# The last expert layer's rows are added to the output by indirect DMA, and the router's softmax moves behind the ranking

## The edit

In layer 1 `x_dram` is the output itself, which is 769 rows long now (row 0 and the last 256 rows take what belongs to no node; the host returns rows 1 to 512). The copy of `x` goes there, all passes add their rows there, and the last pass's rows too: ScalarE and VectorE weigh half of the columns each into `y_last`, and GpSimd sends them after the pass before has landed. The reload, the 0/1 matmuls, the adds and the stores of layer 1 are gone. In both layers the two highest are taken from the logits, the exponentials and weights are worked out behind the places and the first one-hot matrix, the first pass's slot rows come after its gather in another PSUM bank, and fewer filler matmuls (`keep_busy`) stand ahead of the place matmuls. In layer 0 the branch on `n` comes at step 5 of the last planned pass rather than after step 7. The diff, cut:

```diff
@@ -166,6 +166,7 @@
         HALF = 256
         back_hi = view(r_mid, 2, 2 * D, F16, "p (s d) -> p s d", s=2)
         back_lo = view(r_mid, 4, 2 * D, F16, "p (s d) -> p s d", s=2)
+        y_last = view(r_mid, 2, 2 * D, F32, "p (s d) -> p s d", s=2)
         xn_hi = view(r_mid, 8, T * D, F16, "p (t d) -> p t d", t=T)
         xn_lo = view(r_mid, 12, T * D, F16, "p (t d) -> p t d", t=T)
 
...
@@ -274,12 +271,14 @@
         vacant = sb("vacant", [P, 2], F32)
         back_node = sb("back_node", [P, 2], F32)
         back_share = sb("back_share", [P, 2], F32)
...
+        last_i = sb("last_i", [P, 2], U32)
         spare_i = sb("spare_i", [P, 2], I32)
         spare_row = sb("spare_row", [P, 2], F32)
         rows_i = sb("rows_i", [P, PASSES + 2, 2], U32)
...
         list_i = [sb(f"list_i{f}", [1, 24], I32) for f in range(2)]
-        x_dram = [nc.dram_tensor(f"x_dram{f}", [N + 1 + 2 * P, D], F32, kind="Internal").ap() for f in range(2)]
+        x_dram = [nc.dram_tensor("x_dram0", [N + 1 + 2 * P, D], F32, kind="Internal").ap(), out]
 
         pb = [ctx.enter_context(nc.psum_tensor(f"pb{i}", [P, 512], F32)) for i in range(8)]
...
@@ -373,9 +374,9 @@
         bhi_ready = sem("bhi_ready")
...
 
         ex = []
+        FORK = 5
 
         class Expert:
...
@@ -387,6 +388,7 @@
                 self.plan = PLAN[f]
                 self.base = len(self.plan)
                 self.chunks = self.base * J
+                self.branch_at = FORK if f == 0 else J
...
@@ -558,9 +560,9 @@
             return u.to_broadcast(shape)
 
 
-        def slot_bank(s, n):
-
-            return pb[7][0:n, 504 + 4 * s:508 + 4 * s]
+        def slot_bank(s, n, first=False):
+
+            return pb[4 if first else 7][0:n, 504 + 4 * s:508 + 4 * s]
...
@@ -681,9 +683,9 @@
                     load_matrix(1)
 
                 with sp.If(n < 1):
-                    sp.wait_ge(x.y_free, x.base)
-                    reload()
                     if f == 0:
+                        sp.wait_ge(x.y_free, x.base)
+                        reload()
                         next_matrices(x.chunks)
...
@@ -722,10 +724,7 @@
             for e in range(1, ex[1].base):
                 load_pass(ex[1], e)
             more_experts(1)
-            for t in range(T):
-                sp.wait_ge(x_added, T + t + 1)
-                sp.dma_start(out[t * P:(t + 1) * P, :], x_sb[:, t, :]).then_inc(out_done, 16)
-            sp.wait_ge(out_done, 16 * T)
+            sp.wait_ge(x_kept[1], ex[1].x_store)
...
@@ -800,8 +799,7 @@
                     nc.gpsimd.tensor_copy(bias_q[f][:, c:c + 1, :], bias[f][:, bass.ds(w, 1), :]).then_inc(ranked, 1)
                     nc.gpsimd.tensor_copy(room[:, bass.ds(w, 1)], rooms[:, f, q:q + 1]).then_inc(ranked, 1)
 
-            def send_back(f, e):
-
+            def rows_of(f, e):
 
                 x = ex[f]
                 pool.wait_ge(x.slots_ready, e + 1)
@@ -814,6 +812,11 @@
                 pool.wait_ge(x.rows_ready, 4 * e + 3)
                 nc.gpsimd.tensor_copy(rows_i[:, e, :], vacant[:, :]).then_inc(x.rows_ready, 1)
                 pool.wait_ge(x.rows_ready, 4 * e + 4)
+
+            def send_rows(f, e):
+
+
+                x = ex[f]
                 pool.wait_ge(x.y_act, e + 1)
                 pool.wait_ge(x.y_dve, x.tails(e))
                 if e == 0:
@@ -824,18 +827,60 @@
                 pool.wait_ge(x.y_sent, x.sent(e))
                 nc.gpsimd.memset(settled[:, f, 1 + e:2 + e], 0.0).then_inc(x.y_free, 1)
 
+            def last_rows_of():
+
+                pool.wait_ge(back_tab, 3)
+                nc.gpsimd.tensor_scalar(vacant[:, :], last_slots[:, :], 0.0, None, ALU.is_equal).then_inc(rank_step, 1)
+                pool.wait_ge(rank_step, 6 + 2 * NE + 1)
+                nc.gpsimd.tensor_tensor(vacant[:, :], vacant[:, :], spare_row[:, :], ALU.mult).then_inc(rank_step, 1)
+                pool.wait_ge(rank_step, 6 + 2 * NE + 2)
+                nc.gpsimd.tensor_tensor(vacant[:, :], vacant[:, :], last_slots[:, :], ALU.add).then_inc(rank_step, 1)
+                pool.wait_ge(rank_step, 6 + 2 * NE + 3)
+                nc.gpsimd.tensor_copy(last_i[:, :], vacant[:, :]).then_inc(rank_step, 1)
+                pool.wait_ge(rank_step, 6 + 2 * NE + 4)
+
+            def send_last(rows, tiles):
+
+
+                pool.wait_ge(last_weighed, 2)
+                for s, n in tiles:
+                    pool.indirect_dma_start(out, bass.IndirectOffsetOnAxis(ap=rows[0:n, s:s + 1], axis=0),
+                                            y_last[0:n, s, :], None, compute_op=ALU.add).then_inc(last_sent, 16)
+                pool.wait_ge(last_sent, 16 * len(tiles))
+
             def send_all(f):
                 x = ex[f]
                 nc.gpsimd.memset(settled[:, f, 0:1], 0.0).then_inc(x.y_free, 1)
                 follow_order(f)
-                for e in range(x.base - 1):
-                    send_back(f, e)
-                n = count_more(f, pool)
-                with pool.If(n > 0):
+                for e in range(x.base - 2):
+                    rows_of(f, e)
+                    send_rows(f, e)
+                rows_of(f, x.base - 2)
+
+                def more_sends():
                     for i in range(MORE):
                         with pool.If(n > i):
-                            send_back(f, x.base - 1 + i)
+                            if f == 0 or i > 0:
+                                rows_of(f, x.base - 1 + i)
+                            send_rows(f, x.base - 1 + i)
                         nc.gpsimd.memset(settled[:, f, 1 + PASSES + i:2 + PASSES + i], 0.0)
+
+                if f == 0:
+                    send_rows(0, x.base - 2)
+                    n = count_more(0, pool)
+                    with pool.If(n > 0):
+                        more_sends()
+                else:
+                    rows_of(1, x.base - 1)
+                    n = count_more(1, pool)
+                    with pool.If(n < 1):
+                        send_rows(1, x.base - 2)
+                        send_last(rows_i[:, x.base - 1, :], x.tiles(x.base - 1))
+                    with pool.Else():
+                        send_rows(1, x.base - 2)
+                        more_sends()
+                        last_rows_of()
+                        send_last(last_i, x.tiles(None))
 
...
@@ -1061,10 +1106,11 @@
             def experts(f):
                 x = ex[f]
                 gathered_hi(x, 0, 0)
+                end = x.base - 1
                 for e in range(x.base):
                     if x.final(e):
                         n = count_more(f, act)
-                    for j in range(J):
+                    for j in range(x.branch_at if x.final(e) else J):
                         expert_step(x, e, j, e % 2, e == 0)
...
@@ -1075,20 +1121,42 @@
                     act_hi(x, last * J + (J - 1), J - 1, False, x.width(last))
                     turn_in(x, last)
                     act.wait_ge(x.y_psum, last + 1)
-                    act.wait_ge(back_tab, 2 * f + 1)
+                    if f == 1:
+                        act.wait_ge(x.slots_ready, last + 1)
+                        s, m, a, b, y = back_parts(x, last)[0]
+                        nc.scalar.activation(y_last[0:m, s, a:b], pb[y][0:m, a:b], ACT.Identity,
+                                             scale=at_slot(last, s, m)).then_inc(last_weighed, 1)
+                        return
+                    act.wait_ge(back_tab, 1)
                     for s, m, a, b, y in back_parts(x, last):
...
-                with act.If(n < 1):
-                    finish(x.base - 1)
-                with act.Else():
+                def planned_end():
+                    for j in range(x.branch_at, J):
+                        expert_step(x, end, j, end % 2)
+                    finish(end)
+
+                def more_end():
+                    for j in range(x.branch_at, J):
+                        expert_step(x, end, j, end % 2)
                     act.wait_ge(more_ready[f], 1)
...
+
+                if f == 0:
+                    with act.If(n > 0):
+                        more_end()
+                    with act.Else():
+                        planned_end()
+                else:
+                    with act.If(n < 1):
+                        planned_end()
+                    with act.Else():
+                        more_end()
                 return n + (x.base - 1)
...
@@ -1492,22 +1560,24 @@
                 for t in range(T):
                     (ch.add if t < T - 1 else ch.link)(V.max_index(top_i[:, t, :], top[:, t, :], vals[:, t, :]))
                 ch.link(V.tensor_copy(top_f[:, :, :], top_i[:, :, :]))
-                if f == 0:
-                    V.tensor_tensor(rsum[:, :], top[:, :, 1], top[:, :, 0], ALU.subtract).then_inc(rt_logit, 1)
-                    dve.wait_ge(rt_exp, 1)
-                    ch.link(V.tensor_scalar(rsum[:, :], tw[:, :, 1], 1.0, None, ALU.add))
-                    ch.link(V.reciprocal(tw[:, :, 0], rsum[:, :]))
```

(153 more changed lines are left out.)

20 lines of the change are left out of this document (9 added, 11 removed).

## What the kernel has to compute

```python
def _L0_ffn_ref(...):
    logits = x @ router_w + router_b
    top_w, sel = jax.lax.top_k(logits, TOP_K)
    top_w = jax.nn.softmax(top_w, axis=-1)
    tok_w = jnp.zeros((T, E), x.dtype).at[jnp.arange(T)[:, None], sel].add(top_w)
    ...                       # per expert: gate, up, quick_gelu, down; times tok_w, summed
def _L1_ffn_ref(...):
    logits = xf @ Wr.T + br
    probs = jax.nn.softmax(logits, axis=-1)
    top2_prob, top2_idx = jax.lax.top_k(probs, 2)
    comb = jnp.zeros((n, e), x.dtype).at[jnp.arange(n)[:, None], top2_idx].add(top2_prob)
    h = jax.nn.gelu(jnp.einsum('nd,edh->enh', xf, W1) + b1[:, None, :], approximate=False)
    o = jnp.einsum('enh,ehd->end', h, W2) + b2[:, None, :]
    y = jnp.einsum('ne,end->nd', comb, o)

x = x + _L0_gnn_ref(_layernorm(x), ...)
x = x + _L0_ffn_ref(_layernorm(x)[None], ...)[0]
x = x + _L1_gnn_ref(_layernorm(x), ...)
x = x + _L1_ffn_ref(_layernorm(x)[None], ...)[0]
```

## The kernel as it stood

| | before |
|---|---|
| time, median of 3 runs | 658.58 us (656.38 to 662.12) |
| profiled execution: time, span | 656.86 us, 655.0 us |
| TensorE matmul busy | 594.3 us (91%) |
| VectorE busy | 513.1 us (78%) |
| ScalarE busy | 336.6 us (51%) |
| GpSimd busy | 112.6 us (17%) |
| mean DMA rate | 174 GB/s |
| mean granted TensorE clock | 0.975 of full |

### One profiled run, no edit

How to read it: one execution, slowest core, us unless ns; L and a number is a source line. 1 busy time by engine, 2 the same in 40 slices (tenths; PEclk the granted TensorE clock), 3 DMA queues, 4 the chain that set the end, 5 groups by cost and what they waited for, 6 DMA issues and landing times.

```text
span 655.0 us, 19993 instructions
## 1 busy us (share of the span) xinstructions
PE 594.3 (91%) x7713; PEld 467.5 (71%) x7713; DVE 513.1 (78%) x1187; ACT 336.6 (51%) x628; POOL 112.6 (17%) x209
## 2 busy tenths in 40 slices
PE   6999999999779989989996699999988999999982
PEld 3647999974469989989995344444446898899981
DVE  5698999967799999998893695355666988979782
ACT  3552000013358887898875342123033978879780
POOL 2000000001050024333141100000003043324241
PEclk8999999999899998999999899999998999999997
DMA  9903000000769899999814940000024796969835
GB/s 294 341 1 131 3 3 4 2 4 3 258 271 327 315 335 320 328 329 306 292 20 91 392 153 0 1 0 1 2 96 154 244 351 190 369 176 360 235 116 153
DMA packets 34601, 114.12 MB, mean 174 GB/s; under 512 B 5056, under 2 KB 5648, under 8 KB 34368
## 3 DMA queue, kind: packets, MB, share of 16 engines
q1 hardware_dynamic: 29616, 107.20, 45.1%
q0 software_dynamic: 2528, 4.26, 4.4%
q10 hardware_dynamic: 2352, 1.23, 0.8%
HBM read 104.22 MB, written 8.45 MB: 172 GB/s over the span
## 4 chain that ended last, share of the span: by engine, by line
PE 65%; DVE 15%; issue 8%; ACT 7%; DMA 3%; POOL 1%; SPq 1%; POOLq 0%; ACTq 0%; DVEq 0%
PE pb L1871 12%; PE pb L1873 11%; PE pb L1872 11%; PE pb L2001 9%; DVE r_split L1192 6%; PE pb L2139 4%; ACT r_split L885 3%; PE pb L2172 2%; PE pb L2174 2%; PE pb L2173 2%; PE pb L1995 2%; PE pb L1994 2%; PE pb L1891 2%; DMA r_stage<-in_chunks 1%; DVE r_work L1680 1%
## 5 line engine op out<-in xcount | busy, mean ns | idle before, releaser
L1192 DVE SCALAR_TENSOR_TENSOR r_split<-r_stage,r_split 128x1024 f16<-128x1024 f32 (+1 forms) x104 | 142.5, 1384 | 17.2 <-ACT r_split L885 16.3
L1871 PE MATMUL pb<-r_work,r_split 128*128 128x144 f16 (+9 forms) x800 | 143.8, 224 | 11.0 <-DVE r_work L1693 4.6
L1873 PE MATMUL pb<-r_work,r_split 128*128 128x144 f16 (+9 forms) x800 | 143.9, 224 | 0.0
L1872 PE MATMUL pb<-r_work,r_split 128*128 128x144 f16 (+9 forms) x800 | 143.9, 224 | 0.0
L885 ACT ACTIVATE r_split<-r_stage 128x1024 f16<-128x1024 f32 (+1 forms) x104 | 121.9, 1188 | 14.9 <-PE pb L2174 12.6
L2172 PE MATMUL pb<-r_work,r_split 128*128 128x64 f16 (+9 forms) x544 | 98.5, 223 | 5.6 <-DVE r_work L1643 2.3
L2173 PE MATMUL pb<-r_work,r_split 128*128 128x64 f16 (+9 forms) x544 | 98.5, 223 | 0.0
L2174 PE MATMUL pb<-r_work,r_split 128*128 128x64 f16 (+9 forms) x544 | 98.5, 223 | 0.0
L1871 PEld LDWEIGHTS pb<-r_work,r_split 128*128 128x128 f16 x800 | 78.2, 99 | 15.0 <-ACT r_split L885 9.2
L2001 PE MATMUL pb<-r_work 128*128 128x256 f16 x512 | 84.4, 274 | 0.0
L1994 PE MATMUL pb<-r_work 128*128 128x64 f16 x512 | 83.9, 193 | 0.1
(11 more groups left out here) (304 smaller groups left out, 1236.1 us busy)
## 6 DMA issues: line engine op xcount, KB each, us to landing
r_stage<-in_chunks SPq DMA_DIRECT2D x72, 512.0 KB, 5.6
r_stage<-in_chunks SPq DMA_DIRECT2D x32, 768.0 KB, 5.6
r_gnn<-in_chunks SPq DMA_DIRECT2D x32, 768.0 KB, 6.5
r_gnn<-in_cheb_lin SPq DMA_DIRECT2D x3, 1024.0 KB, 8.9
x_dram<-x_sb SPq DMA_DIRECT2D x12, 256.0 KB, 6.5
r_split<-in_cheb_lin SPq DMA_DIRECT2D x3, 1024.0 KB, 14.8
x_sb<-x_dram SPq DMA_DIRECT2D x8, 256.0 KB, 5.3
x_sb<-in_x SPq DMA_DIRECT2D x4, 256.0 KB, 3.4
```

The lines of the kernel that those rows point to most:

```text
L1192: V.scalar_tensor_tensor(x.lo(g), x.stage(g), W_SCALE, x.hi(g), ALU.mult, ALU.subtract)\
L1871: MM(o, sh, mh, start=start, stop=False)
L1872: MM(o, sh, ml, start=False, stop=False)
L1873: return MM(o, sl, mh, start=False, stop=stop)
```

## Forecast, written ahead of the run

It took layer 1's end and both routing stages, where VectorE's small operations hold TensorE up, as the bound: 7 us, 1.8 us and 1.3 us, branch nothing, about 10 us off 658.6, so 648.5 us, between 644 and 653.5.

## Timing with the edit

Faster: a run takes 0.72% less time than it did.

The changed kernel took 653.55 us (median of 11 runs, 650.68 to 654.17) against 656.97 us (11 runs) of the kernel before. The ratio is 0.9928 with a 95% interval of 0.991 to 0.9947, so 3.5 to 5.9 us less, some 4.7 us by the ratio (the two medians differ by 3.4 us). The profiled execution spans 652.3 us, 2.7 us less than that of before.

The account below looks back on a forecast made before the run.

Parts of the forecast that it names:

- the class that was given 0.13: The outcome that the changed kernel's time lies within 1% of the kernel before, chance 0.13.
- The end: End of layer 1: dropping the reload of x, last add and store for one more issue and landing saves 7 us.
- one more issue and landing: End of layer 1: GpSimd sends the last pass's rows, 1.4 to 1.6 us to issue and 2.4 us to land.
- the close: End of layer 1: after the last landing near 647.6 us only some closing work follows, to 648 us.
- the landing of the pass before the last: End of layer 1: last issue 1.36 us from 639.63, then 2.42 us until the rows have landed at 643.4.
- The branch: Layer 0: the branch on n moved to step 5 of the last planned pass, counted as nothing.
- its strongest way to be slower: Both layers: few filler matmuls and layer 0's new jump make TensorE lose clock or await code, 15 us, giving 663; slower 0.04.
- The routing: Both routing stages: VectorE's small operations leave the path, 1.3 us net in layer 0 and 1.8 us net in layer 1.
- The forecast's two terms for layer 1: Layer 1's routing: some 2.8 us of operations leave the path; weights behind the first one-hot matrix give 1 us back.

## Review

### Why the forecast had the direction right and the size wrong

The forecast was 10 us less than the 658.6 us of the first three runs of the kernel before, at 648.5 us, within 644 to 653.5. The measured ratio, 0.9928, is 4.7 us less (3.5 to 5.9), and the median of 653.55 us lies just past the upper end of that range. The direction was right, the gain about half of what was forecast. More than 1% faster had been given 0.83; the measured 0.7% falls into the class that was given 0.13.

**The main cause of the measured gain is the shorter routing, not the new end.** The routing part alone, built into the kernel before, took 653.27 us, a ratio of 0.9928 (0.9896 to 0.996), as much as the whole change. The new end alone took 656.7 us, 0.997 (0.9944 to 0.9995), some 2 us. These intervals overlap a little; in the traces' stages the routing gains 4.6 us and the end 2.6 us in the means. The product of the two ratios is 0.990. The whole change is at 0.9928, and the earlier branch in layer 0, which is in neither of the two parts, takes 1.4 us back in the traces.

**The end, forecast 7 us, was the step that failed most.** From the first issue of the rows of the pass before the last to the end of the span it was 17.31 us in the kernel before and 16.31 us with the routing part alone; with the new end it is 14.03, 14.31 and 14.34 us in three traces. That is 2.6 us less in the mean. The forecast was 10.3 us for this stretch: the first landing after 5.7 us, one more issue and landing of 4.1 us, and 0.4 us to close. The issue and landing came out at 4.2 us, as forecast. Two other terms were mis-sized.

The larger one is the close. The span did not end 0.4 us after the last landing, as it did behind SyncE's store, but 2.9 us after it. In these 2.9 us GpSimd first jumps over the code of the other branch and then runs its closing `DRAIN`, 2.19 us long. The kernel before has the same instruction, 2.11 us long, but it was over at 646.5 us, while SyncE was still reloading `x`; the forecast made GpSimd the last engine and allowed 0.4 us for its close. With nothing for GpSimd to jump over, 2.5 us were left, 2.12 us of them the `DRAIN`. With SyncE waiting for the last landing and GpSimd going to its end at once, the `DRAIN` began early but lasted until 1.1 us behind the landing, 1.4 us were left, and the stretch took 12.71 us. Why it lasted 5.05 us there stays open.

The other term is the landing of the pass before the last: from its first issue 5.74 and 5.85 us with the old end, 6.64 to 7.03 us in five traces with the new one. Its cause was not tried and stays open.

**The branch, counted as nothing, costs 1.4 us.** With the planned path in the Else at step 5, TensorE stands for 2.2 to 2.6 us with nothing to wait for, in all three traces with the early branch, and two steps that were 2.8 us apart are 5.1 to 5.5 us apart. Queues of instruction code move data at the time. With the branch put back the stall is gone and the time is 650.92 us, a ratio of 0.9881 (0.9837 to 0.9926). In the changed kernel's own trace the granted clock, 1.0 before, is also at 0.62 and then 0.52 for 4 us behind the stall, near the lower of TensorE's two levels (1.2 of 2.4 GHz); in the other two it stays at 1.0. The reload of x behind it hides a part of the stall: from step 3 to the layernorm it takes 25.2, 24.7 and 25.4 us in three traces with the early branch, 23.0 to 24.3 us in four without it, 1.4 us in the means. The forecast had named a stand of TensorE at the new jump, with its clock lost or code awaited, as its strongest way to be slower, but at both layers and with 15 us. The Trainium skill, Runtime: NRT & Kernel Launch, section Instruction fetch mechanics, says that a taken branch whose target lies outside the small window of loaded code has to wait for a DMA fetch of it; the trace agrees, with 2.3 us on TensorE and packets on an instruction queue that had none there before.

**The routing, forecast 1.3 us for layer 0 and 1.8 us for layer 1, was under-sized.** From the logits to the first expert step it is 12.6 and 13.0 us with the old order and 10.6 to 11.2 us with the new one in layer 0, 2.0 us less in the means; in layer 1 11.5 and 12.2 against 9.2 to 9.4 us, 2.6 us less. The forecast's two terms for layer 1 were nearly right: 2.8 us of operations off the path, and 1 us given back because the weights now stand ahead of the first casts of the gathered rows. The first one-hot matrix comes 3.2 us earlier in the means, and the first cast only 2.2 us earlier, as VectorE still has the weights and the expert order to do when the gather is over. The forecast did not have the 0.4 us gained between the first cast and the first step, which rest on two traces of the old order that differ by 0.7 us there. In layer 0 the one-hot matrix comes 2.5 us earlier and the first cast 2.0 us, so that all that was gained up to the cast is still there at the first step. A later suspicion, that layer 1 gives its gain back in the passes, fell too: with the routing alone TensorE's granted clock was low for longer in the second gather (0.50 to 0.75 for 8 us), but the passes take 136.62 us against 136.61. How much of the gain is the new order and how much the smaller number of filler matmuls was not tried apart.

The means add up to 2.0 + 2.6 + 2.6 - 1.4 = 5.8 us, at the far edge of the measured 3.5 to 5.9 us. The routing gained 1.5 us more than forecast and so hid a part of what the end and the branch missed; that was luck.

### What to carry to other kernels

When a chain at the end of a program is replaced, price its last step as the whole way to the end of the span, with the closing instructions of the engine that will then be last: here GpSimd's, some 2.1 us, had run beside the reload, and with the new end they stand behind the last landing (2.9 us to the end rather than 0.4 us). A branch moved to hide its jump has to be priced where it will stand: here it stopped TensorE in the middle of its work. Whether the planned path as the fall-through at the same place would have spared that was not tried. Small serial operations between two stages that have to wait for them return most of their time when taken off the path: here 3.2 us up to the first one-hot matrix and 2.6 us at the first expert step of layer 1.

### What the runs showed of the hardware

- GpSimd's closing `DRAIN` took 2.1 to 2.2 us in six traces, whether it lay beside other engines' work or at the very end. Where it began with GpSimd's last send still under way, it took 5.05 us and ended 1.1 us behind that landing. From the last landing to the end of the span it was 2.9 us, 2.5 us without a jump ahead of the `DRAIN`, and 1.4 us in that last case, all behind the same indirect DMA.
- A branch to the Else in the middle of TensorE's work cost it 2.2 to 2.6 us in three traces. The granted clock fell behind it in one of them only: there the last steps of layer 0 (step 3 to step 7) took 11.72 us, with the clock at 1.0 in the two others 10.0 and 10.4 us, and 7.68 us in the kernel before.
- The same code ahead of the first routing took 175.9 to 178.5 us in seven traces, a spread of 2.6 us beside a measured gain of 4.7 us.
